# A sparse-attention block: two groups leave one more pair of slots to TensorE and merge three times instead of four

## The edit

In groups 0 and 1 the merge of pair 1 into pair 3 is taken out, and the merge of pair 3 into pair 4 takes its place as the third. Slots 2 and 3 (pair 1, with pair 0 added into it) are left to TensorE beside slots 8 and 9 (and 10 in the odd unit). One run of filler products, after the projection of group 0, has 20 instead of 36. The lists of steps are unchanged; a `merge 3` of group 0 or 1 is skipped. Two waits follow from `MERGES` by themselves: what `attention` waits for, and what the load of unit u waits for (`spread_in`): while TensorE reads any slot of a chunk, the load waits for the projection, otherwise for the last merge that reads the chunk.

```diff
 MERGES = (
-    ((1, 0), (3, 2), (3, 1), (4, 3)),
-    ((1, 0), (3, 2), (3, 1), (4, 3)),
+    ((1, 0), (3, 2), (4, 3)),
+    ((1, 0), (3, 2), (4, 3)),
     ((1, 0), (3, 2), (3, 1), (4, 3)),
...
-KEEP = ((5, 0), (6, 0), (5, 0), (13, 0), (7, 0), (8, 0), (11, 2), (4, 0), (11, 0), (7, 0), (5, 3), (10, 0), (36, 4), (26, 0), (5, 5), (7, 7), (22, 7),)
+KEEP = ((5, 0), (6, 0), (5, 0), (13, 0), (7, 0), (8, 0), (11, 2), (4, 0), (11, 0), (7, 0), (5, 3), (10, 0), (20, 4), (26, 0), (5, 5), (7, 7), (22, 7),)
```

## What the kernel has to compute

```python
def block(x):                                   # x: 4 x 1024 x 128
    x = x + layernorm(attention(layernorm(x)))
    x = x + layernorm(spikes(layernorm(x)))
    return x

def attention(x):                               # 16 heads of 8
    q, k, v = heads(x @ Wq.T + bq), heads(x @ Wk.T + bk), heads(x @ Wv.T + bv)
    mask[i, j] = (j == i) or (j == i - 2**n for n = 0..floor(log2(i + 1)))
    a = softmax(where(mask, q @ k.T, 0.0) / sqrt(8))
    return (a @ v) @ Wo.T + bo

def spikes(x):
    y = square(relu(x @ W_fc.T)) @ W_proj.T
    return mean of the spikes of 5 leaky integrate-and-fire steps fed with y
```

## Baseline

| what | value |
|---|---|
| time, median of 2 runs | 209.44 us (209.14 to 209.74) |
| time of the profiled execution, its span | 208.51 us, 206.4 us |
| busy: TensorE, VectorE, ScalarE, GpSimd | 181.9, 164.3, 132.1, 160.2 us |
| GpSimd merges | 36, together 76.3 us |
| load of 1024 KB into `ws`, issue to landing, median | 8.2 us |
| largest shares of the chain that ended last | VectorE 26%, GpSimd 24%, DMA 14%, ScalarE 13%, TensorE 10% |

### Its profile

One profiled execution on the slowest core, in us unless ns is written; L12 is line 12 of the kernel. 1 busy time (PEld: TensorE's weight loads), 2 busy tenths in 40 slices (PEclk: granted clock), 3 DMA queues, 4 the chain that ended last, 5 costly groups with the idle time before them and its releaser, 6 DMA issues.

```text
span 206.4 us, 4097 instructions
## 1 busy us (share of the span) xinstructions
PE 181.9 (88%) x1358; PEld 104.9 (51%) x1358; DVE 164.3 (80%) x382; ACT 132.1 (64%) x390; POOL 160.2 (78%) x186
## 2 busy tenths in 40 slices
PE   7978987786999499999899998999976999999970
PEld 5543534243476067446256654644725645475750
DVE  4599779799899796999999999869962797644053
ACT  2499987636022315786969439779509859689970
POOL 6341482989999995999999999899994899944153
PEclk9999999998899889999999999999999999999997
DMA  4980007986994995996981896997868550011003
GB/s 102 256 201 5 2 25 199 219 189 160 218 225 113 243 230 154 229 216 155 245 208 30 212 227 158 228 240 165 231 153 211 126 131 2 7 47 51 0 3 102
DMA packets 18390, 30.54 MB, mean 148 GB/s; under 512 B 2753, under 2 KB 15042, under 8 KB 16322
## 3 DMA queue, kind: packets, MB, share of 16 engines
q10 hardware_dynamic: 4176, 22.22, 46.6%
q1 hardware_dynamic: 14194, 8.07, 14.8%
HBM read 25.17 MB, written 5.11 MB: 147 GB/s over the span
## 4 chain that ended last, share of the span: by engine, by line
DVE 26%; POOL 24%; DMA 14%; ACT 13%; issue 10%; PE 10%; ACTq 1%; POOLq 1%; DVEq 0%
DVE qk L893 10%; POOL ws L663 10%; DMA packed<-wt 9%; DVE ws L956 8%; DMA ws<-packed 5%; ACT marks L830 4%; DVE x_all L978 3%; POOL rstd_out L582 2%; ACT xn_in L684 2%; POOL rstd_ff L582 2%; PE xbank L1241 2%; POOL wt L602 2%; PE xbank L1119 2%; PE v_bank L1128 1%; ACT squares_in L783 1%
## 5 line engine op out<-in xcount | busy, mean ns | idle before, releaser
L663 POOL TENSOR_TENSOR ws<-ws 128x1024 f32<-128x1024 f32 (+1 forms) x36 | 76.3, 2122 | 3.3 <-DVE ws L956 2.4
L893 DVE SCALAR_TENSOR_TENSOR qk<-q_bank,bias_cols,kT 128x1024 f32<-128x1024 f32 (+3 forms) x48 | 50.4, 1107 | 2.9 <-PE q_bank L1112 2.9
L956 DVE TENSOR_TENSOR ws<-v_bank,ws 128x896 f32<-128x896 f32 (+4 forms) x54 | 47.9, 903 | 2.0 <-DMA ws<-packed 1.7
L1169 PE MATMUL scores<-qk,head_sum 128*32 128x448 f32 (+2 forms) x256 | 22.1, 468 | 3.4 <-DVE qk L893 3.4
L1213 PE MATMUL xbank<-hid,wproj 128*128 128x512 f32 (+1 forms) x56 | 24.8, 542 | 0.0
L1204 PE MATMUL xbank<-xnT_ff,wfc 128*128 128x512 f32 (+1 forms) x48 | 23.5, 577 | 0.0
L815 ACT ACTIVATE hid<-xbank 128x512 f32<-128x512 f32 (+1 forms) x24 | 13.5, 569 | 12.8 <-PE xbank L1204 7.8
L830 ACT ACTIVATE marks<-xbank,sign_bias 128x512 bf16<-128x512 f32 (+1 forms) x35 | 18.7, 638 | 1.2 <-PE xbank L1213 1.2
L821 ACT ACTIVATE hid<-hid 128x512 f32<-128x512 f32 (+1 forms) x32 | 19.1, 609 | 0.3
L1194 PE MATMUL xbank<-wo,ws 128*64 128x128 f32 x312 | 19.0, 276 | 0.0
L1194 PEld LDWEIGHTS xbank<-wo,ws 128*64 128x64 f32 x312 | 16.8, 137 | 1.5 <-issue 1.5
(11 more groups left out here) (140 smaller groups left out, 356.8 us busy)
## 6 DMA issues: line engine op xcount, KB each, us to landing
ws<-packed ACTq DMA_DIRECT2D x16, 1024.0 KB, 8.2
ws<-packed ACTq DMA_DIRECT2D x4, 768.0 KB, 9.2
packed<-wt SPq DMA_DIRECT2D x16, 128.0 KB
ws<-packed ACTq DMA_DIRECT2D x4, 512.0 KB, 8.7
x_all<-x SPq DMA_DIRECT2D x7, 256.0 KB, 5.4
out<-x_all SPq DMA_DIRECT2D x7, 256.0 KB, 2.3
packed<-wt SPq DMA_DIRECT2D x4, 96.0 KB
x_all<-x SPq DMA_DIRECT2D x2, 128.0 KB, 2.8
```

The costliest lines, as they stand in the source:

```text
L663: e.tensor_tensor(out=a, in0=a, in1=b, op=ALU.add).then_inc(merged, 1)
L893: return v.scalar_tensor_tensor(out=qk[:, h, k:k + slots, t0:HALF], in0=q_bank[:, t0:HALF].unsqueeze(1).to_broadcast([P, slots, HALF - t0] ...
L956: return v.tensor_tensor(out=w, in0=steps_of(tokens, o - o2, slots, [CH, i1 - i0], [1, CH]), in1=w, op=ALU.mult)
L1169: last = t.matmul(scores[32 * j:32 * j + 32, to, :], head_sum[:, half, :], qk[:, u % 2, k, tok:tok + CH], start=half == 0, stop=half == 1)
```

## Expected

Between 40 and 100 us the chain was taken to run mostly along nearly always busy VectorE, with spread-weight loads between. Waits of +1.0 and +1.5 us gave +2.5 us, less some slack: 211.5 us, range 209.2 to 213.9.

## Timing with the edit

The edit cost 1.5% of the run time.

| | before | after |
|---|---|---|
| time, median | 209.55 us (26 runs, 205.4 to 215.95) | 212.53 us (27 runs, 208.74 to 216.66) |
| time of the profiled execution, its span | 208.51 us, 206.4 us | 211.17 us, 209.3 us |
| busy: TensorE, VectorE, ScalarE, GpSimd | 181.9, 164.3, 132.1, 160.2 us | 183.5, 164.5, 132.0, 155.6 us |
| GpSimd merges | 36, 76.3 us | 34, 71.5 us |

The ratio is 1.0148, with an interval of 1.0094 to 1.0201: the change is slower, by about 3.1 us (0.0148 x 209.55). Executions of one kernel on one chip spread over as much as 12 us, so all ratios here compare undisturbed executions alone, and can differ from the ratio of the medians.

A forecast was written before the change was run, and what follows sets the result against it.

The forecast's parts named there:

- the two waits: Sum of unit 2 waiting for a merge, +1.0 us; load of unit 3's slots 0 to 3 waiting for group 1's projection, +1.5 us.
- the sum of +2.5 us: Total of the two late waits, +1.0 and +1.5 us, before some slack after.
- GpSimd's merges are not on the path: Groups 0 and 1 each lose one 2.38 us merge on GpSimd; none of the removed merges lies on the chain.
- The wait of the sum: GpSimd's sum of unit 2 ends near 57.4 us, not 55.72; VectorE's reciprocal, at 56.33 us, waits about 1 us.
- The projection: TensorE, per group: 16 more small products take about 0.95 us; group 1's projection ends near 84.1 us, not 83.11.
- The load of unit 3: Slots 0 to 3 wait for group 1's projection and land near 92.3 us; VectorE wanted them at 90.75: about 1.5 us.
- ScalarE's standstill: ScalarE, whose queue issues unit 3's load, stands still 4 us for group 1's projection; no separate term in the sum.
- Less some slack after: After the two waits, some of the +2.5 us is lost in slack; no size given.

## Afterwards

### Why the prediction was right

The forecast was 211.5 us (209.2 to 213.9), about 2 us over the kernel before; measured were 212.53 us and a ratio of 1.0148 (1.0094 to 1.0201), about 3.1 us. The direction and the two waits named as its ground were right; one term was mis-sized, and one consequence was left without a price. That the sum of +2.5 us came so near is partly luck: VectorE was 2.3 us late at 93 us, near that sum, but ScalarE's loads were 6.1 us late by 152 us, and a standstill that the kernel before had at 154 us took most of that up.

**Main cause.** The change makes GpSimd's sum of unit 2 wait for a merge that needs VectorE's last pair of slots, and the load of slots 0 to 3 of unit 3 wait for TensorE's projection of group 1. With both waits taken out (the sum one step earlier, a buffer of its own for that load), and the two merges fewer, the longer projections and the shorter filler all kept, the kernel took 207.49 us, against 212.80 us for its control on the same chip, which is the changed kernel with the same buffers laid out and both waits left in, with no overlap of the single runs; on another chip it came to 1.0040 (0.9973 to 1.0108) of the kernel before. So the two waits carry the loss, or most of it: on the control's chip the ratio to the kernel before was 1.0139 (1.0057 to 1.0222) without the waits and 1.0397 (1.0301 to 1.0493) with them. A remainder for TensorE's longer projections is not excluded; without the waits TensorE was busy 20.0 of the 20 us between 100 and 120 us (19.4 before), and VectorE stood 1.46 us for the scores of unit 7, where it had stood 0.70 us. The gap of 5.3 us to the control is larger than the change's own 3.1 us, and the change was not run on that chip, so the exact share stays open.

How the loss divides between the two waits is less clear: with only one of them taken out the ratios were 1.0158 (1.0048 to 1.0268) and 1.0154 (1.0097 to 1.0210), as slow as the change; put into the kernel before, the load's wait alone gave 1.0161 (1.0106 to 1.0216), but both together 1.0061 (1.0000 to 1.0122) on another chip. On both of these chips the medians show no loss against the kernel before (207.34 against 207.79 us, 210.18 against 213.65 us), so what either wait costs by itself is not shown. TensorE's clock does not explain the change: its granted mean was 0.977 before and 0.975 after.

**GpSimd's merges are not on the path.** Right: the prediction counted nothing for the two merges saved, and with both waits out and the merges still saved the kernel was no faster than before (1.0040). GpSimd's busy time fell from 160.2 to 155.6 us, and its wait for ScalarE before unit 4's differences rose from 2.07 to 4.47 us.

**The wait of the sum, forecast 1.0 us.** Right: VectorE's reciprocal began at 57.37 us instead of 56.33 us, after 0.93 us of idle time that ended with the sum. That it costs 1.0 us at the end is not shown: with the change in group 0 alone VectorE stood 1.04 us there, and the kernel took 0.9998 of the time before (0.9889 to 1.0107), an interval that holds both nothing and 1.0 us.

**The projection, forecast 0.95 us longer.** This term of the sum was mis-sized: it grew by 1.75 us, from 2.84 to 4.59 us. The prediction divided 2.84 us by 48 rows and multiplied by the 16 products that the program adds; but the timeline shows two rows for each of these products (48 rows before, 80 after, for 24 and 40 in the program), so it should have been 32 x 2.84 / 48 = 1.9 us.

**The load of unit 3, forecast 1.5 us late for VectorE.** Nearly right, by two errors that cancel. The prediction had the load go out near 84.1 us, that is 85.1 us with the 1.0 us of the sum's wait, and land 8.2 us later. It went out at 85.92 us, 0.8 us later for the longer projection, but landed within 7.1 us; VectorE stood 1.23 us.

**ScalarE's standstill, forecast 4 us and given no price.** It stood 5.26 us, and what followed is the part of the delay that the sum lacked. TensorE stood 1.95 us for ScalarE's normalised rows. Unit 4's small write was issued 1.5 us behind the last of the late loads (93.29 after 91.82 us; 91.96 after 87.14 us in the kernel before). It took 8.02 us to land, where the load behind it went out 3.7 us after the issue in the kernel before; ScalarE stood 2.93 us for it, and VectorE 1.66 us at 107.28 us. The delay was 4.6 us there. With the load's wait put alone into the kernel before, the same trail appears without the longer projection: ScalarE standing 3.51 and 2.88 us, VectorE 1.71 us. But a price of its own for ScalarE's standstill is not shown: with the load moved to SyncE's list ScalarE went on, VectorE stood 2.34 us for the data, and the ratio was 1.0209 (1.0145 to 1.0273).

**A standstill that the prediction and the runs did not single out.** Near 66 to 76 us ScalarE stands for the last small write of unit 2: 6.06 us in the change, 9.41 us with the sum earlier, 10.84 us with the own buffer, 5.98 us without both waits, 10.00 us with the change in group 0 alone, and not at all in the kernel before, where the load behind that write went out at 66.48 us. With the sum earlier TensorE then stood 1.34 us for ScalarE. Since it is there without the waits too, and in the kernel that was not slower by its ratio (0.9998), it does not overturn the main cause; whether it hides what a single cure gains stays open.

**"Less some slack after."** Right. Of the 4.6 us at 107 us, 2.9 us were left at the end of the span. Near 154 us ScalarE issues the load of slots 4 to 7 of unit 7, once their write has landed; in the kernel before it stood 4.9 us for that write, in the changed one it came there 5.5 us later (154.57 against 149.03 us) and stood only 1.4 us, for TensorE. From this load on the profiled executions need nearly the same time to the end:

| kernel | that load issued, us | span, us | rest, us |
|---|---|---|---|
| before | 153.90 | 206.4 | 52.5 |
| change | 155.93 | 209.3 | 53.4 |
| change in group 0 alone | 153.89 | 206.4 | 52.5 |
| both waits in the kernel before | 155.90 | 208.4 | 52.5 |
| change, sum earlier | 155.96 | 209.7 | 53.7 |
| change, own buffer for unit 3 | 156.19 | 208.8 | 52.6 |
| change, load by SyncE | 154.34 | 207.2 | 52.9 |
| load's wait alone in the kernel before | 152.55 | 205.1 | 52.6 |
| change without both waits, on two chips | 150.28, 151.74 | 203.5, 204.3 | 53.2, 52.6 |

So a delay counts by what is left of it when that load goes out, which may be why two delays need not add up. That a later kernel always loses less there is not shown: ScalarE stood for that write 4.61 us too with both waits in the kernel before, and 4.90 us in the change with the own buffer. These are single executions on several chips, and the one with the load's wait alone has a shorter span than that of the kernel before, though its ratio is 1.0161; why the write took 8.08 us in the kernel before, and did not hold ScalarE in the changed one, was not tried and stays open.

### What to carry to other kernels

Before work is moved from a busy engine to another, ask what each buffer's refill waits for: here leaving two more slots to TensorE turned a load's wait for a merge into a wait for the projection, and the engine that issues the load stood with it, 5.26 us. Where steps run in a fixed order, taking one out moves the next one into its place, and its own inputs may not be ready there; look at what stands behind it. And two small delays on one path need not cost their sum: test them one by one and together, beside a control on the same chip.

### What the runs showed of the hardware

- A product of two f32 operands shows as two TensorE rows: 16 products more in the program gave 32 rows more (48 to 80), and 1.75 us. The bf16 filler products show as one row each (26 rows for 26 in the program).
- A small write beside large loads: 128 KB from SyncE's list landed within 3.7 us in the kernel before and took 8.02 us in the changed one, when the 1024 KB loads of ScalarE's list had been issued 5.9 us later. The Trainium skill says in "DMA: Bandwidth & Descriptors", section "Issuing engines are not separate DMA queues", that transfers started by different engines run on the same 16 DMA engines and interleave. The trace agrees as far as it goes: another list did not keep the write clear of the loads.
- TensorE's granted clock near 70 to 76 us was not the same in every execution of one kernel. Without both waits it was 1.00 from 60 to 80 us on one chip and 0.91 on another, where it fell to 0.50 (the 1.2 GHz level) from 72 to 74 us. In both TensorE began again at 70.2 us, after standing 2.8 us for VectorE; the keys of unit 6 began at 75.85 us with the full clock and at 77.44 us with the fall, 1.6 us later. What made the clock fall in the one and not in the other stays open.
- One kernel's executions differed by more than the effect under study: the kernel before took 202.97 to 213.81 us in 11 runs on one chip, and 208.02 to 214.77 us in 11 on another.
